# A Mamba-2 layer gated by a feed-forward block: within-chunk products split over the array's column halves, and an earlier copy in the dt chain

## What was changed

In the first phase ScalarE's `cum_rows_out(n)` moves from behind `x_high(n + 1)` into `high(n + 1, "k")`, behind its second conversion; `cum_columns` comes ahead of `x_high`, and `chunk_decays` ahead of `high(n + 1, "r")`. In the second phase each head's product, one matmul of 128 stationary columns and 96 (or 64) moving ones, becomes two of 64 by 64 that write the upper and the lower 64 partitions; the two units of one h are made in one go, the second in the bank of `g_ps`. VectorE and GpSimd follow in order.

```diff
-            def high(n, w, first_tile=False):
+            def high(n, w, first_tile=False, between={}):
...
+                    if k in between:
+                        between[k]()
...
                     columns(n + 1)
-                    high(n + 1, "k")
+                    high(n + 1, "k", between={1: lambda: cum_rows_out(n)})
+                else:
+                    cum_rows_out(n)
+                cum_columns(n, first_tile)
+                if not last_tile:
                     x_high(n + 1)
-                cum_rows_out(n)
                 tanh_gate(n, 0, first_tile)
                 tanh_gate(n, 1, first_tile)
-                cum_columns(n, first_tile)
+                chunk_decays(n)
                 if not last_tile:
                     high(n + 1, "r")
-                    chunk_decays(n)
...
+        within_ps = [diag_ps, g_ps]
...
                 decay_state(n, 0)
+                add_skip(n, 0)
                 decay_state(n, 1)
-                add_skip(n, 0)
+                add_skip(n, 1)
                 decay_state(n, 2)
                 gate_y(n, 0)
-                add_and_gate(n, 1)
+                gate_y(n, 1)
                 add_and_gate(n, 2)
                 decay_state(n, 3)
...
-                nc.vector.tensor_tensor(part[:, i % 2, :], part[:, i % 2, :], diag_ps[:, :], ALU.add)\
+                nc.vector.tensor_tensor(part[:, i % 2, :], part[:, i % 2, :], within_ps[i % 2][:, :], ALU.add)\
...
                 z_gate(n, 2)
+                add_within(n, 1)
                 xdt(7)()
                 add_state(n, 1)
                 mask(n, 2)
-                add_within(n, 1)
+                mask(n, 3)
                 from_before(n, 2, first_tile)
-                mask(n, 3)
                 z_gate(n, 3)
                 add_state(n, 2)
                 add_within(n, 2)
                 from_before(n, 3, first_tile)
+                add_within(n, 3)
                 add_state(n, 3)
-                add_within(n, 3)
...
                 if not first_tile:
-                    pe.wait_ge(S["gm_done"], n)
+                    pe.wait_ge(S["part_sum"], 4 * n)
...
-            def diag(n, i, first_tile):
...
-                for m in range(HALF - 1, -1, -1):
-                    lead = 32 if m else 0
-                    lo = m * HEAD - lead
-                    hi = (m + 1) * HEAD
-                    last = nc.tensor.matmul(diag_ps[:, lo:hi], lm[:, i, m, :],
-                                            xd[:, c, h * 512 + lo:h * 512 + hi], start=True, stop=True)
-                last.then_inc(S["diag_done"], 1)
+            def diag_pair(n, h, first_tile):
+
+                pe.wait_ge(S["lm_done"], n * 4 + 2 * h + 2)
+                if h:
+                    pe.wait_ge(S["part_sum"], n * 4 + 2)
+                elif not first_tile:
+                    pe.wait_ge(S["o_mult"], C * n)
+                for c in range(C):
+                    for m in range(HALF):
+                        cols = slice(m * HEAD, (m + 1) * HEAD)
+                        for r in (0, P // 2):
+                            last = nc.tensor.matmul(within_ps[c][r:r + P // 2, cols], lm[:, 2 * h + c, m, r:r + P // 2],
+                                                    xd[:, c, h * 512 + m * HEAD:h * 512 + (m + 1) * HEAD],
+                                                    start=True, stop=True)
+                    last.then_inc(S["diag_done"], 1)
...
                 new_state(n, 0)
-                diag(n, 0, first_tile)
+                diag_pair(n, 0, first_tile)
                 x_pair(n, 6, first_tile)
                 z_part(n, 2, first_tile)
                 off(n, 1)
                 x_pair(n, 7, first_tile)
                 new_state(n, 1)
-                diag(n, 1, first_tile)
                 off(n, 2)
                 z_part(n, 3, first_tile)
                 new_state(n, 2)
-                diag(n, 2, first_tile)
+                diag_pair(n, 1, first_tile)
                 off(n, 3)
                 new_state(n, 3)
-                diag(n, 3, first_tile)
```

## The program it belongs to

```python
xn = layernorm(x)
# attn: a state-space layer (16 heads of 64, state 128)
zxbcdt = xn @ W_in                          # z, x/B/C, dt
dt = softplus(zxbcdt[..., -16:] + dt_bias)
xBC = silu(conv4(xBC) + conv_b)
y = ssd(x * dt, -exp(A_log) * dt, B, C)     # Y_diag (within a chunk) + Y_off (from the state before)
y = (y + x * D) * silu(z)
s = rmsnorm(y) * norm_w @ W_out
# ffn: token-shifted mixes xr, xk of xn
g = silu(sigmoid(xr @ W_r.T) * (relu(xk @ W_k.T)**2 @ W_v.T))
out = x + s * g
```

## The kernel as it stood

| | |
|---|---|
| median of 3 runs | 2668.63 us (2668.52 to 2669.13) |
| profiled execution | 2664.22 us, span 2662.5 us |
| PE busy | 2481.2 us (93%) |
| DVE busy | 1975.7 us (74%) |
| ACT busy | 1423.9 us (53%) |
| POOL busy | 867.2 us (33%) |
| line 1498 (`diag`), PE | 2048 records, 242.4 us busy |
| mean granted TensorE clock, 0 to 800 us | 0.93 |
| mean granted TensorE clock, 1000 to 2663 us | 1.00 |

### Its profile

The page is one execution under the profiler, slowest core; times in us unless marked ns, Lnnn a source line. Parts: engine busy times, 40 slices in busy tenths (PEclk is TensorE's granted clock), DMA queues, the critical chain, the costliest instruction groups (busy, mean ns, idle before and its releaser), DMA issues.

```text
span 2662.5 us, 45914 instructions
## 1 busy us (share of the span) xinstructions
PE 2481.2 (93%) x13776; PEld 2036.0 (76%) x13776; DVE 1975.7 (74%) x3869; ACT 1423.9 (53%) x3211; POOL 867.2 (33%) x868
## 2 busy tenths in 40 slices
PE   6899998989967999999999999999999999999998
PEld 4676776767756888788888788888878888877886
DVE  4766767677657777787778787778788778788776
ACT  4544454444446555555555555556555556555553
POOL 2323323232212332334332334333334433233433
PEclk8999999999988999999999999999999999999999
DMA  5232322223133222222222222322232322222220
GB/s 184 89 109 82 112 74 110 84 86 112 66 115 103 87 72 72 84 99 85 93 72 72 80 96 88 98 72 72 72 104 80 100 77 72 72 96 88 90 72 32
DMA packets 137962, 234.86 MB, mean 88 GB/s; under 512 B 19152, under 2 KB 61136, under 8 KB 137424
## 3 DMA queue, kind: packets, MB, share of 16 engines
q1 hardware_dynamic: 137936, 234.54, 25.8%
HBM read 164.22 MB, written 70.29 MB: 88 GB/s over the span
## 4 chain that ended last, share of the span: by engine, by line
PE 40%; DVE 16%; issue 7%; ACT 5%; POOL 1%; ACTq 0%; DVEq 0%; DMA 0%; SPq 0%; POOLq 0%
PE s_proj L1412 15%; PE s_off_ps L1412 7%; DVE ahead_w_in_raw L1227 6%; PE s_diag_ps L1498 6%; PE s_state_ps L1412 3%; PE s_off_ps L1474 3%; PE s_state_ps L1482 3%; ACT ahead_w_in_raw L1090 3%; DVE ahead_w_in_raw L1264 2%; PE s_turn L1511 2%; DVE s_x_tok L1268 2%; ACT ahead_w_in_raw L1115 2%; DVE ahead_w_in_raw L1297 1%; DVE ahead_w_in_raw L1243 1%; DVE ahead_w_in_raw L1261 1%
## 5 line engine op out<-in xcount | busy, mean ns | idle before, releaser
L1227 DVE SCALAR_TENSOR_TENSOR ahead_w_in_raw<-s_proj,ahead_taps,ahead_w_in_raw 128x256 f32<-128x256 f32 x960 | 460.9, 480 | 211.9 <-ACT ahead_w_in_raw L1090 204.8
L1412 PE MATMUL s_proj<-s_x_hi,s_w_hi 128*128 128x260 f32 x1280 | 383.3, 299 | 26.5 <-DVE s_w_lo L1273 19.8
L1412 PE MATMUL s_proj<-s_x_lo,s_w_hi 128*128 128x260 f32 x1280 | 363.8, 284 | 0.0
L1412 PE MATMUL s_proj<-s_x_hi,s_w_lo 128*128 128x260 f32 x1280 | 362.2, 283 | 0.0
L1115 ACT ACTIVATE ahead_w_in_raw<-ahead_w_in_raw,s_cum 128x128 f32<-128x128 f32 x1024 | 324.9, 390 | 37.5 <-DMA ahead_w_in_raw<-cum_rows 37.5
L1046 POOL TENSOR_TENSOR s_gate<-s_gate,s_residual 128x512 f32<-128x512 f32 x64 | 82.1, 1283 | 750.8 <-DVE s_gate L1312 750.8
L1498 PEld LDWEIGHTS s_diag_ps<-ahead_w_in_raw 128*128 128x128 f32 x2048 | 248.7, 192 | 61.2 <-issue 61.2
L1103 ACT ACTIVATE ahead_w_in_raw<-ahead_w_in_raw 128x256 f32<-128x256 f32 x320 | 131.9, 412 | 299.8 <-DVE ahead_w_in_raw L1227 296.3
L1412 PEld LDWEIGHTS s_proj<-s_x_hi,s_w_hi 128*128 128x128 f32 x1280 | 243.2, 190 | 30.7 <-DVE s_w_lo L1273 20.3
L1090 ACT ACTIVATE ahead_w_in_raw<-s_proj,ahead_tap_bias,ahead_taps 128x256 f32<-128x256 f32 x320 | 177.5, 555 | 161.2 <-PE s_proj L1412 161.2
L1011 POOL TENSOR_TENSOR s_state<-s_state,s_dec 128x512 f32<-128x512 f32 x128 | 144.6, 1130 | 358.1 <-PE s_off_ps L1474 358.1
(11 more groups left out here) (193 smaller groups left out, 6286.1 us busy)
## 6 DMA issues: line engine op xcount, KB each, us to landing
ahead_w_in_raw<-cum_rows SPq DMA_DIRECT2D x128, 512.0 KB, 3.7
s_xh<-xh_cols SPq DMA_DIRECT2D x32, 520.0 KB, 4.6
s_xl<-xl_cols SPq DMA_DIRECT2D x32, 520.0 KB, 5.7
f_u<-in_L_attn_u SPq DMA_DIRECT2D x16, 1024.0 KB, 5.4
xh_cols<-f_xs_hi SPq DMA_DIRECT2D x16, 1024.0 KB, 4.5
xl_cols<-f_xs_lo SPq DMA_DIRECT2D x16, 1024.0 KB, 7.0
s_gate<-gate_rows SPq DMA_DIRECT2D x32, 512.0 KB, 4.1
s_residual<-in_L_attn_u SPq DMA_DIRECT2D x32, 512.0 KB, 5.0
```

Source lines behind the costliest of these rows:

```text
L1227: nc.vector.scalar_tensor_tensor(acc[:, q % 2, :], proj_ps[q % 2][:, t + 1:t + 1 + T], taps[:, j, t:t + 1], acc[:, q % 2, :], ALU.mult, AL ...
L1412: last = nc.tensor.matmul(out, a(k), b(k), start=(k == 0 and j == 0), stop=(k == blocks - 1 and j == 2))
```

## Timing with the edit

The edit saved 2.5% of the run time.

| | before | after |
|---|---|---|
| median | 2668.57 us (4 runs, 2664.46 to 2669.13) | 2600.95 us (4 runs, 2599.05 to 2602.02) |
| span of the profiled execution | 2662.5 us | 2600.3 us |
| first phase, to the start of the first projection | 800.4 us | 717.4 us |
| state-space phase, from there to the end | 1862.1 us | 1882.9 us |

The ratio is 0.9749 (95% interval 0.9732 to 0.9766): faster by 67.6 us. The two phases moved in opposite directions: the first gained 83.0 us, the second lost 20.8 us.

The account below looks back on a forecast made before the run. TensorE was taken to bound both phases; 2668.6 us less 66 us for the first phase and 35 us for the state-space phase gave 2568 us, range 2530 to 2615 us.

Parts of the forecast that it names:

- The copy as TensorE's wait: First phase: TensorE stands 3.44 us a tile for ScalarE's copy of the cumulative rows; moved, the copy comes before TensorE asks.
- The clock behind the wait: First phase: just after the stall, matmuls are 430 ns apart, later 230 ns; about eight such cost 1.6 us more.
- The part given back: First phase: ScalarE and VectorE have work left at the tile's start, so 66 us counted of 75 us.
- Weight loads as the limit, and overlapping halves: State-space phase, within-chunk products: weight loads seem to limit; overlapping column halves would save about 1.8 us a pair, 115 us.
- The end-of-tile chain gives back about half: State-space phase: the chain over GpSimd and VectorE gives back about half of 115 us; 35 us counted.
- The way to slower: State-space phase: array switching drains, halved loads keep most fixed cost; adds 220 us, giving 2820 us; chance of slower 0.04.

## Looking back

### Why the prediction was right in direction and in its range, and wrong on one half

The main cause of the 67.6 us is the first phase. With its change alone the kernel took 2582.78 us, 84.6 us less than before; the column halves and their new order then cost 18.2 us, because the granted clock fell in 28 of their 32 tiles.

**The copy as TensorE's wait: right.** The prediction said that TensorE stood 3.44 us in each tile for ScalarE's copy of the cumulative rows, and that the copy could run some 5.7 us sooner. After, the wait is gone. With the copy moved and nothing else, 67.9 us came off.

**The clock behind the wait: right in kind, too small.** It counted 1.6 us a tile, 24 us, for matmuls at half speed behind the wait. The same 2836 records took 32.1 us less. The idle time gained 48.1 us.

**The part given back: wrong.** It took 9 us off a sum of 75 us, for work that ScalarE and VectorE would still have at the next tile's start. Nothing was given back: the first phase gained 83.0 us in the traces. The two smaller moves are why. With the copy alone, a wait of 0.94 us a tile came at the next step of the chain; moving the column copies ahead as well took that away.

**Weight loads as the limit, and overlapping halves: right in kind, the size too large.** It took the weight loads for the limit of these products, could not tell whether the halves overlap, and put 1.8 us a pair on it if they do. They do: 32 records in 0.99 us are 31 ns a record, while half the columns one after the other would take an estimated 54 ns, half of a whole record's 108 ns. Switches included, a unit gained 0.56 us (2.60 to 2.04 us from the state product to the next product), 1.1 us a pair. The Trainium skill ("TensorEngine Tiling (Array Packing)", Tiling Modes, Key Properties) says that different tiles can execute weight loads and matmuls in parallel; the trace agrees, 31 ns against 54 ns. The same section of the Trainium skill says that a change of the tiling mode drains the engine; no row shows a drain as such, and about 0.1 us shows ahead of a unit, 0.96 us from the state product in place of 0.87 us.

**The end-of-tile chain gives back about half: the step that failed.** The prediction counted a gain of 35 us for the second phase, and 18.2 us were lost. It read the change as a cheaper matmul whose saving is given back in a flat share; it followed neither the other engines' waits nor the clock. Two things came in place of that share. First, more than half is given back: with the halves in the old order, where the clock stayed at 1.00, the kernel took 2564.86 us, so the form brings 17.9 us, and 52 of the 69 us that TensorE saves turn into waits for VectorE. Second, the new order brings a wait. A pair starts only when both of its masks are done, and VectorE finishes the second mask of the later pair 2.18 us after TensorE has come to it. In 28 of 32 tiles the granted clock fell behind that wait (0.53 in one of them, where the second pair took 1.73 us a unit, as long as whole matmuls at full speed), and a tile took about 58.25 us. In the four tiles that kept the full clock behind the same wait a tile took 56.75 us, less than the 57.39 us of before. So the loss is the clock's: 28 tiles of 1.5 us are 42 us, against about 20 us that 32 tiles of 0.6 us would have gained; the 22 us between them are near the 18.2 us lost. The wait, 69.6 us in all, costs nothing that shows at full clock. With the wait taken per unit and nothing else changed the kernel took 2574.04 us, 26.9 us less, and the clock fell in 11 tiles in place of 28.

**The way to slower: did not happen.** It took 0.11 us a record if the halves did not overlap; at full clock a record took 0.031 us.

So 2568 us was 33 us too low: about 19 us too little gain for the first phase, about 53 us too much for the second. That 2601 us lies in the range of 2530 to 2615 us is in part luck, since the two errors have opposite signs.

### What to carry to other kernels

A small copy on an engine that is half idle can be the longest wait of the engine that is never idle; look at what its queue holds ahead of the copy, and move the next links of the same chain with it, or the wait moves one link on. When work is grouped, the group waits for the last of its inputs: check when that one is ready before counting what the grouping saves, and give each member its own wait. A wait on TensorE is priced with the slow matmuls behind it, and those can eat what a faster form of the matmul brings: here the wait was free at full clock, and the slow matmuls were the whole loss. To part the two, compare tiles of one trace that have the same wait at either level of the clock. Where an order needs no such wait, keep it: the halves in the old order, at 2564.86 us, are the fastest kernel here.

### What the runs showed of the hardware that was not expected

- A wait of 2.18 us ahead of the second pair was followed by 3.6 us at a granted clock of 0.53, the lower level nearly throughout. The same wait was followed by a fall in 28 of 32 tiles and by 1.00 in four. With waits of 1.07 us and 0.73 us in its place the clock fell in 11 of 32, and either way a fall cost 1.5 us a tile. In the kernel with halves in the old order TensorE's longest wait in a tile looked at was 1.24 us, and the clock read 1.00 from 1000 to 2200 us.
- Half-array matmuls of 64 by 64 columns in fp32, alternating between the two column halves, ran at 31 ns a record, and leaving and entering that form cost about 0.1 us each time.
- Two masks of VectorE took 2.1 us each while GpSimd multiplied, and GpSimd's products 2.2 us each; before, the medians were 1.22 us for the mask and 1.28 us for the product, and in the tile looked at one mask took 2.13 us, the one beside GpSimd's products. The new order put two there: the mean of a mask went from 1.45 to 1.68 us.
